# A token stage regrouped: tokens on all 128 partitions, a second norm without a centred copy, variance rows four to a column

## The diff under test

The second norm no longer makes a centred copy. Its variance is the mean of squares less the square of the mean, each summed from uncentred columns; the scaled but uncentred tokens go into the recurrence, whose input weight is multiplied by the centring matrix once at the start. The rows of the first and second norm lie in four blocks of 32 partitions by 98 columns instead of two of 64 by 196, and the spread takes one matmul of 392 columns against a masked wide copy instead of two of 196. The third norm and the logits go by groups of 512 tokens (7) instead of chunks of 392 (8). Routing columns hold 128 tokens each: 50 columns instead of 64 of 98, with 4 picks instead of 5 and 50 row stores instead of 64.

```diff
-NG = 2 * UNITS
+PT = 128
+BLOCKS_T = -(-CHUNKS * CW // PT)
+NG = 2 * BLOCKS_T
+RG = -(-BLOCKS_T // 4)
-PICKS = ((0, 13), (13, 26), (26, 39), (39, 52), (52, 64))
+PICKS = ((0, 13), (13, 26), (26, 39), (39, 50))
-LATE = 36
+LATE = 28
 ...
 def deviations(i, n, c):      # ScalarE
+            if n == 1:
+                act.wait_ge(mul_done[0].h, mul_done[0].upto(i, c + 1))
 ...
+            if n == 2:
+                nc.scalar.activation(sq_wide[:, c % 2, 0:wide_of(c)], bank(c % 2)[:, 0:wide_of(c)], ACT.Square
+                                     ).then_inc(sq_done[2].h, 1)
+                return
+            if n == 1:
+                nc.scalar.activation(by_window(sq[:, c % 2, :]), tT[c], ACT.Square, bias=lnb_c).then_inc(sq_done[n].h, 1)
+                return
 ...
+        def square_mean(i, grp):
 ...
+            nc.scalar.activation(mean_sq[:, grp, :], bank(grp)[:, 0:HQ], ACT.Square
+                                 ).then_inc(mean2_done.h, 1)
 ...
 def inverse_deviation(i, n, grp):      # VectorE
-            nc.vector.tensor_copy(rs_parts[:, grp, :], rs[:, grp, :]).then_inc(hi_part_done[n].h, 1)
+            nc.vector.tensor_copy(hi[:, grp, :].bitcast(F32R), rs[:, grp, :]).then_inc(hi_part_done[n].h, 1)
             dve.wait_ge(hi_part_done[n].h, hi_part_done[n].upto(i, grp + 1))
-            for lo in (32, 96):
-                low = rs_parts[lo:lo + 32, grp, :]
-                last = nc.vector.tensor_tensor(low, rs[lo:lo + 32, grp, :], low.bitcast(F32), ALU.subtract)
-            last.then_inc(parts_done[n].h, 1)
+            nc.vector.scalar_tensor_tensor(parts[:, grp, :].bitcast(F32R), hi[:, grp, :], neg_low, rs[:, grp, :],
+                                           ALU.mult, ALU.add).then_inc(parts_done[n].h, 1)
+            dve.wait_ge(parts_done[n].h, parts_done[n].upto(i, grp + 1))
+            nc.vector.tensor_tensor(rs_wide[:, grp], parts[:, grp, :].unsqueeze(1).broadcast_to([128, 4, HQ]),
+                                    blockmask.unsqueeze(2).broadcast_to([128, 4, HQ]), ALU.mult
+                                    ).then_inc(wide_done[n].h, 1)
+
+        def variance_left(i, grp):
+            dve.wait_ge(mean2_done.h, mean2_done.upto(i, grp + 1))
+            nc.vector.tensor_tensor(mean_sq[:, grp, :], bank(2 + grp)[:, 0:HQ], mean_sq[:, grp, :], ALU.subtract
+                                    ).then_inc(var1_done.h, 1)
 ...
 def scale(i, n, c):      # VectorE, second norm
-                nc.vector.tensor_tensor(z1[:, cols], dev[:, cols], r, ALU.mult).then_inc(mul_done[1].h, 1)
+                dve.wait_ge(mul_done[0].h, mul_done[0].upto(i, CHUNKS))
+                nc.vector.scalar_tensor_tensor(by_window(z1[:, cols]), tT[c], lnb_c, by_window(r), ALU.add, ALU.mult
+                                               ).then_inc(mul_done[1].h, 1)
 ...
 def centred(i, n, c):      # TensorE
-            elif n == 1:
-                pe.wait_ge(mul_done[0].h, mul_done[0].upto(i, c + 1))
-                mm(by_window(out), centre, tT[c], start=True, stop=True).then_inc(d_mm[1].h, 1)
 ...
 def variance(i, n, c):      # TensorE
-            for part in range(2):
-                last = mm(bank(2 + grp)[64 * part:64 * part + 64, 0:HC], mean_rows[:, lo:lo + 64],
-                          sq[:, c % 2, HC * part:HC * part + HC], start=(k == 0), stop=(k == GC - 1))
+            for part in range(4):
+                last = mm(bank(2 + grp)[32 * part:32 * part + 32, 0:HQ], stat,
+                          sq[:, c % 2, HQ * part:HQ * part + HQ], start=(k == 0), stop=(k == GC - 1))
+            if n:
+                for part in range(4):
+                    last = mm(by_window(bank(grp)[32 * part:32 * part + 32, 0:HQ]), stat,
+                              tT[c][:, 2 * part:2 * part + 2, :], start=(k == 0), stop=(k == GC - 1))
             last.then_inc(var_mm[n].h, 1)
 ...
+        def third_variance(i, g):
 ...
+            mm(bank(2)[0:32, 0:wide_of(g)], piece_rows[:, lo:lo + 32], sq_wide[:, g % 2, 0:wide_of(g)],
+               start=(g == 0), stop=(g == RG - 1)).then_inc(var_mm[2].h, 1)
 ...
 def spread_rows(i, n, c):      # TensorE
-            for part in range(2):
-                last = mm(bank(6 + c % 2)[:, HC * part:HC * part + HC], from_rows[:, 2 * (c % GC) + part, :],
-                          rs_parts[:, grp, :], start=True, stop=True)
-            last.then_inc(bc_mm[n].h, 1)
+            mm(bank(6 + c % 2)[:, 0:CW], from_rows[:, c % GC, :], rs_wide[:, grp].rearrange("p a b -> p (a b)"),
+               start=True, stop=True).then_inc(bc_mm[n].h, 1)
 ...
 def logits(i):      # TensorE
-            for c in range(CHUNKS):
-                lo, p = 16 * (3 - c // 2), 64 * (c % 2)
-                last = mm(bank(4)[p:p + 64, 0:CW], wr_rows[:, lo:lo + 64], t2[:, c * CW:c * CW + CW],
-                          start=(c < 2), stop=(c >= CHUNKS - 2))
+            for g in sorted(range(RG), key=lambda g: (g % 4, g)):
+                lo, p = 16 * (3 - g % 4), 64 * (g // 4)
+                last = mm(bank(4)[p:p + 64, 0:wide_of(g)], wr_rows[:, lo:lo + 64], t2[:, 4 * PT * g:4 * PT * g + wide_of(g)],
+                          start=(g % 4 == 0), stop=(g in (3, RG - 1)))
 ...
 def last_part(i):      # TensorE: first loop scales the first norm and sums the second, second loop runs the recurrence
-                if 2 <= k < CHUNKS + 2:
-                    centred(i, 1, k - 2)
                 if k >= 3:
                     variance(i, 1, k - 3)
 ...
-                if 3 <= k < CHUNKS + 3:
-                    centred(i, 2, k - 3)
-                if k >= 4:
-                    variance(i, 2, k - 4)
+                for g in range(RG):
+                    if last_chunk(g) + 3 == k:
+                        centred(i, 2, g)
+                for g in range(RG):
+                    if last_chunk(g) + 4 == k:
+                        third_variance(i, g)
```

More of the change, by code:

```diff
@@ L44 @@
 MLOADS = 7
-PREP_STEPS = 14
+PREP_STEPS = 15
 M_STEPS = 5
@@ L49 @@
 HC = CW // 2
+HQ = CW // 4
 WINDOW = 64 + 2 * GC - 2
+NARROW = 32 + 2 * GC - 2
 TOKENS = IMAGES * SIDE * SIDE
-NG = 2 * UNITS
+PT = 128
+BLOCKS_T = -(-CHUNKS * CW // PT)
+NG = 2 * BLOCKS_T
+RG = -(-BLOCKS_T // 4)
+REST = CHUNKS * CW - (BLOCKS_T - 1) * PT
+QN = -(-NG // 4)
 GROUPS = EXPERTS * (EXPERTS - 1) // 2
@@ L77 @@
 K_HALF = K_PAIR + 3
-CONSTS = K_HALF + 2
+K_NARROW = K_HALF + 2
+K_BLOCK = K_NARROW + NARROW
+K_LOW = K_BLOCK + 4
+K_PIECE = K_LOW + 1
+CONSTS = K_PIECE + 32 + 2 * RG - 2
 S_BACK = 0
[L80 to L83, removed]
+S_RANK = S_BACK + 128 * GC
+S_ONE = S_RANK + PT
+S_OWN = S_ONE + PT
+S_ID = S_OWN + PT
 STAGED = S_ID + NG
@@ L130, in steps_of_unit, with wide_of, last_chunk, in_group @@
     return range(0)
+def wide_of(g):
+    return min(4 * PT, CHUNKS * CW - 4 * PT * g)
+def last_chunk(g):
+    return (4 * PT * g + wide_of(g) - 1) // CW
+def in_group(g):
+    return min(8, NG - 8 * g)
+def late_by(c):
+    return min(4 * c, NG - LATE)
 def row_of(k):
@@ L151, in constants @@
             c[64 * j:64 * j + 64, K_MEAN + 2 * GC - 2 + 32 * copy + j] = 1.0 / CH
+    for j in range(2):
+        c[64 * j:64 * j + 64, K_PIECE + 2 * RG - 2 + j] = 1.0 / CH
+    for copy in range(2):
+        for j in range(2):
+            c[64 * j:64 * j + 64, K_NARROW + 2 * GC - 2 + 16 * copy + j] = 1.0 / CH
+    c[:, K_BLOCK:K_BLOCK + 4] = np.arange(128)[:, None] // 32 == np.arange(4)
+    c[:, K_LOW] = -((np.arange(128) % 32) // 16)
     for h in range(HEADS):
@@ L177, in staged @@
         for j in range(2):
-            for part in range(2):
+            for part in range(4):
                 for k in range(GC):
[L180 to L185, removed]
-    for n in range(NG):
-        q, u, m, r, j = n // 16, (n // 8) % 2, (n // 4) % 2, (n // 2) % 2, n % 2
-        s, w, t = p // TOK, 2 * q + j, p % TOK
-        c[0:ROWS2, S_ID + n] = (m * SIDE + (t // WS) * 8 + 4 * s + 2 * r + u) * SIDE + (t % WS) * 8 + w
+                    lo = S_BACK + 128 * k + 64 * j
+                    c[32 * part + 16 * copy + 2 * row_of(k) + j, lo:lo + 64] = 1
+    c[:, S_RANK:S_RANK + PT] = np.triu(np.ones((PT, PT)), 1) + PICK * np.eye(PT)
+    c[:, S_ONE:S_ONE + PT] = 1
+    c[:, S_OWN:S_OWN + PT] = PICK * np.eye(PT)
+    for n in range(NG):
+        col = PT * (n // 2) + np.arange(PT)
+        chunk, patch, t = col // CW, col % CW // TOK, col % TOK
+        m, r, u = chunk // 4, chunk // 2 % 2, chunk % 2
+        s, w = patch % 2, 2 * (patch // 2) + n % 2
+        c[:, S_ID + n] = (m * SIDE + (t // WS) * 8 + 4 * s + 2 * r + u) * SIDE + (t % WS) * 8 + w
     return c
@@ L228, in program @@
     centre = const[:, K_CENTRE:K_CENTRE + 128]
+    piece_rows = const[:, K_PIECE:K_PIECE + 32 + 2 * RG - 2]
     mean_rows = const[:, K_MEAN:K_MEAN + WINDOW]
+    mean_narrow = const[:, K_NARROW:K_NARROW + NARROW]
+    blockmask = const[:, K_BLOCK:K_BLOCK + 4]
+    neg_low = const[:, K_LOW:K_LOW + 1]
     headmask = const[:, K_HEAD:K_HEAD + HEADS]
-    rank = const[0:ROWS2, K_RANK:K_RANK + EXPERTS]
```

(84 more changed lines are left out.)

238 lines of the change are left out of this document (127 added, 111 removed).

## What the kernel has to compute

```python
# x: 32 images, 56 x 56, 64 channels -> 100352 tokens of 64
x = conv_attention_block(x)          # windowed attention, depthwise convs, silu FFN; then
xo = 0.5 * y + xo
x = (xo - mean(xo)) / sqrt(var(xo) + 1e-5) * ln_g + ln_b             # first norm
t = tokens(x)
z = (t - mean(t)) / sqrt(var(t) + 1e-5)                              # second norm
h = scan(lambda h, x: tanh(x @ W_ih.T + b + h @ W_hh.T), z)          # 512 steps, 16 sequences
t = t + h
xn = (t - mean(t)) * rsqrt(var(t) + 1e-5)                            # third norm
# xn -> router (8 experts, top 2) -> experts with gelu -> t + weighted sum
```

## Where the time went without the edit

| what | value |
| --- | --- |
| median of three runs | 4413.98 us |
| the profiled execution: its own time / its span | 4410.67 us / 4408.8 us |
| busy share PE / DVE / ACT / POOL | 88 / 65 / 53 / 61 % |
| row stores from GpSimd, `rows_scratch<-rows,pos_u` (98 rows each) | x1096, 983 ns each |
| row stores of phase 2, `out_y<-orow,ids` (128 rows each) | x896, 1043 ns each |
| stretch 3100 to 3150 us, after the last iteration | PE, DVE and ACT idle, GpSimd busy 31.07 us |

### Profiler output for the unedited kernel

How to read it: one execution, slowest core, us unless ns; L and a number is a source line. 1 busy time by engine, 2 the same in 40 slices (tenths; PEclk the granted TensorE clock), 3 DMA queues, 4 the chain that set the end, 5 groups by cost and what they waited for, 6 DMA issues and landing times.

```text
span 4408.8 us, 92805 instructions
## 1 busy us (share of the span) xinstructions
PE 3886.8 (88%) x29823; PEld 2529.0 (57%) x29823; DVE 2884.1 (65%) x7300; ACT 2356.4 (53%) x4519; POOL 2697.3 (61%) x3113
## 2 busy tenths in 40 slices
PE   4999999999999999999999999993299999999996
PEld 3665756657566576675766757651155555555553
DVE  4664756647666576664766756652288888888885
ACT  2454554554545545455454554541176666666664
POOL 3464666646655465664665546654377777777777
PEclk9999999999999999999999999995599999999998
DMA  4111211112111121121211211110122222222221
GB/s 103 28 33 28 58 36 38 41 31 56 37 37 43 32 54 37 36 47 32 50 37 35 57 27 44 38 33 14 37 81 75 77 74 76 76 76 76 75 67 28
DMA packets 499015, 216.24 MB, mean 49 GB/s; under 512 B 370755, under 2 KB 472632, under 8 KB 498538
## 3 DMA queue, kind: packets, MB, share of 16 engines
q1 hardware_dynamic: 434794, 157.05, 14.9%
q0 software_dynamic: 63744, 53.26, 4.2%
HBM read 91.70 MB, written 89.99 MB: 41 GB/s over the span
## 4 chain that ended last, share of the span: by engine, by line
PE 48%; DVE 18%; DMA 11%; issue 10%; ACT 6%; POOL 4%; SPq 2%; POOLq 1%; DVEq 0%; ACTq 0%
DMA out_y<-orow,ids 11%; PE banks L1548 5%; PE banks L1579 5%; PE banks L1561 3%; PE banks L1625 3%; PE banks L1611 3%; DVE weighed L1461 3%; POOL out_y L778 2%; PE banks L1527 2%; PE banks L1589 2%; PE banks L1533 2%; PE banks L1614 2%; DVE xrow L1450 2%; PE banks L1641 2%; DVE mx L1093 2%
## 5 line engine op out<-in xcount | busy, mean ns | idle before, releaser
L717 POOL DMA_INDIRECT rows_scratch<-rows,pos_u x1096 | 1077.1, 983 | 780.2 <-issue 657.5
L778 POOL DMA_INDIRECT out_y<-orow,ids x896 | 934.3, 1043 | 328.2 <-issue 299.9
L990 ACT ACTIVATE g<-banks,bst 128x512 f32<-128x512 f32 x896 | 565.5, 684 | 152.4 <-PE banks L1895 151.9
L822 ACT ACTIVATE probs<-probs 128x392 f32<-128x392 f32 x512 | 273.1, 536 | 634.8 <-DVE probs L1097 619.2
L686 POOL TENSOR_SCALAR k_heads<-k_sb,const 128x392 f32<-128x392 f32 x516 | 322.8, 638 | 415.4 <-issue 329.9
L1895 PE MATMUL banks<-xs,wst 128*128 128x512 f32 x1792 | 469.3, 404 | 37.5 <-issue 33.7
L1548 PE MATMUL banks<-k_heads,q_diag 128*128 128x196 f32 x2048 | 459.2, 347 | 21.5 <-issue 18.0
L1906 PE MATMUL banks<-g,w2st 128*64 128x512 f32 x1792 | 439.1, 611 | 0.0
L1895 PEld LDWEIGHTS banks<-xs,wst 128*128 128x128 f32 x1792 | 320.9, 189 | 129.0 <-issue 65.9
L697 POOL TENSOR_SCALAR v_heads<-v_tok,const 128x256 f32<-128x256 f32 x516 | 282.8, 569 | 167.5 <-DVE v_tok L1086 151.2
L1548 PEld LDWEIGHTS banks<-k_heads,q_diag 128*128 128x128 f32 x2048 | 325.4, 190 | 41.9 <-issue 24.0
(11 more groups left out here) (236 smaller groups left out, 7281.7 us busy)
## 6 DMA issues: line engine op xcount, KB each, us to landing
v_all<-v_tok SPq DMA_DIRECT2D x1032, 32.0 KB
rl<-rows_scratch SPq DMA_DIRECT2D x224, 136.0 KB
w2st<-in_W2pair SPq DMA_DIRECT2D x224, 128.0 KB
x_in<-in_x SPq DMA_DIRECT2D x272, 98.0 KB
rows_scratch<-pad SPq DMA_DIRECT2D x16, 1632.0 KB, 7.8
rows_scratch<-rows,pos_u POOLq DMA_INDIRECT x1096, 2.2
out_y<-orow,ids POOLq DMA_INDIRECT x896
rows_scratch<-pad SPq DMA_DIRECT2D x1, 4352.0 KB, 17.1
```

What stands on the lines that cost most here:

```text
L717: nc.gpsimd.indirect_dma_start(rows_dram, bass.IndirectOffsetOnAxis(ap=pos_u[:, col:col + 1], axis=0), rows[:, col, :], None, bounds_check ...
L778: nc.gpsimd.indirect_dma_start(out_rows, bass.IndirectOffsetOnAxis(ap=ids[:, k % 4, r:r + 1], axis=0), orow[:, k % 4, r, :], None, bounds_ ...
L990: nc.scalar.activation(g[:, k % 2, j, :], bank(j), ACT.Gelu, bias=bst[:, k % 2, j % 2, j // 2:j // 2 + 1]).then_inc(g_done.h, 1)
```

## Expected

TensorE was taken to bound the kernel where the change acts. About 11 us of 191 in each of 16 iterations, 176 us, plus 12 us of stores made 188; 174 were taken, giving 4240 us, range 4170 to 4325.

## On the chip

The edit saved 2.4% of the run time.

The kernel after takes 4312.73 us (median of 8 runs, 4309.17 to 4314.65), the kernel before 4417.03 us (median of 8); the ratio is 0.9762, with a 95% interval of 0.9751 to 0.9772. That is 104 us less where 174 us were forecast.

The account below looks back on a forecast made before the run.

Parts of the forecast that it names:

- First norm and gap, 2.3 us less: Before the first loop: halved reciprocal and shorter split save 1.3 us; the first norm's narrower sums save 1 us.
- First loop, 3.7 us less: Centring matmul gone, one spread of 392 columns, narrow sums side by side: a chunk needs some 1.1 us instead of 1.56.
- a lesser loss: TensorE's clock falls when it has gaps, as the first loop ran at 0.86 after the gap; no size given.
- Second loop, 1 us less: Eight spreads cheaper by 0.28 us each, half paid back by third sums that no longer run in pairs.
- Between the loops, 1 us less: The same halving of row work between first and second loop, less the new square and subtraction, gives 1 us.
- Attention, 3 us less: Seven transposes and six pick matmuls of about 0.25 us fewer, and less of VectorE at attention's end.
- The end, 12 us less: Last stores, running alone after phase 1, fall from 64 to 50 at about 1 us each.
- The way to end slower that the prediction named: First two norms' narrow sums cost 0.28 us each, not side by side: about 4450 us; chance of slower 0.07.

## Review

### Why the prediction was right in direction and too large

The forecast was 4240 us (4170 to 4325), 174 us less, from about 11 us saved in each of 16 iterations and 12 us at the end. Measured were 104 us, from 4.4 us an iteration and 27 us at the end. (An iteration was 182 us, not 191: the stretches that were added up there were longer than one period.)

The main cause of the gain is what became shorter in the first norm, its sums and TensorE's wait for its rows, not the missing centred copy; the end behind the last iteration gave another 27 us. The stage from the FFN to the first spread fell from 24.03 to 20.86 us, 51 us in 16 iterations: eight sums of 0.31 instead of 0.49 us make 1.4 us of it by the trace, and a run that put an unused matmul of 98 columns behind each sum and a second reciprocal into each row chain made the stage 1.55 us longer. The rest, some 1.8 us, goes with TensorE's wait for the first group's rows, 2.0 us before and nothing after. Two things shortened the chain of row work that it waited for, and no run separates them. The reciprocal takes 0.77 instead of 1.37 us on half the columns. And the split of the rows, which took some 2.9 us there before, had a copy on GpSimd beside it in every iteration; the same split took about 1.0 us in the first loop, where no copy ran, and in the kernel after the copy ends earlier. So the wait may have gone because the copy moved, and not because the rows are narrower. With the centred copy put back alone the kernel took 4298.6 us, not more than the 4312.7 without it.

The main cause of the shortfall is TensorE's clock, with the third norm's sums behind it. Seven unused matmuls in TensorE's gaps took the kernel from 4312.7 to 4253.4 us; the third norm's sums of 512 columns split over two column groups of the array took it to 4274.6; both together to 4227.9, under the forecast.

That the total fell inside the range is in part luck: an iteration saved 4.4 us instead of 11, and the end gave 15 us more than was counted. With the end as counted the time would be about 4328 us, above the range.

- **First norm and gap, 2.3 us less: the right way, too small.** Measured 3.2: 1.4 from the sums, priced at 1, and the rest from the wait in the gap, priced at 1.3. The four narrow pieces do run side by side: four of 98 columns take 0.31 us, two of 196 took 0.49. The Trainium skill says in "TensorEngine Tiling (Array Packing)", section "Theoretical Speedup", that a dimension of 32 or less gives up to four times. The trace agrees in kind: one such matmul took 0.98 us for 512 columns, so by our estimate 98 would take about 0.19 and four in a row 0.75, and four took 0.31, 2.4 times less.
- **First loop, 3.7 us less: the work was right, the time not.** Measured 2.2. The prediction said some 1.1 us a chunk; with the unused matmuls in the gaps and the clock at 1.00 it is 0.84 (the spread of 392 columns 0.37 of it, priced at 0.26), and the loop takes 10.97 us, 4.5 less than before. In the kernel as changed the granted clock was 0.74 and a chunk took 1.44. So leaving out the centred copy does pay once the clock holds: with the copy and the clock at 1.00 the loop took 12.91 us.
- **The clock as "a lesser loss", left out of the sum: the step that failed.** The row was there: before, the first loop ran at 0.86 after a gap. The change removed TensorE work in a stretch that then waits for VectorE: the second group's rows came 1.59 us late in the iteration shown, behind gaps of 0.37 and 0.63 us, and the clock fell from 2.4 to 1.2 GHz for half the loop (granted clock 0.74) and again for the start of the next (0.94). Filling the gaps is worth 59 us. The Trainium skill says in "TensorE: Matmul & The Clock Gate", section "Part 1: The HAM clock gate", that the throttled state is the default and activity releases it. The runs agree: more work gave 1.00 in place of 0.74, both with the copy back and with the unused matmuls.
- **Second loop, 1 us less: wrong sign.** Measured 2.3 more. The prediction took 0.28 us off each of eight spreads and let the third sums' lost pairing pay back half of it, 1.1 us. The spreads did not get cheaper: at full clock one of 392 columns takes 0.28 us to the start of the next matmul (1473.11 to 1473.39), and two of 196 took 0.31 (1506.69 to 1507.00), not the 0.54 that busy time over count had given. The sums cost more: six of 0.98 us against eight pairs of 0.49 are 2.0 us more. The slow start adds to it (first input matmuls 1.68 us instead of 0.93): in the run with an unused matmul behind each of the first norm's sums, where this loop is unchanged, it took 26.1 us in the ten iterations that kept the clock at 1.00, against 27.0.
- **Between the loops, 1 us less: nothing.** From the second norm's first spread to the recurrence it is 1.16 us against 1.13. Before, TensorE did not wait for the second norm's first rows, so a shorter chain had nothing to give there; now it waits 0.88 us for them (mean), as its sums end earlier.
- **Attention, 3 us less: 0.8, and a term was missing.** From the first attended unit to the convolution the time fell from 84.5 to 82.7 us. But the logits now go by 512 columns, where one group has no partner and another one of 64 columns: from their start to the first attended unit it took 16.8 instead of 15.8 us. The prediction had no term for that.
- **The end, 12 us less: 27.** The count took only the last 14 stores, at about 1 us. The late stores of the iteration before run alone there too: 92 stores became 72, one every 1.27 us, 25 us less; the routing pause between them, from store to store, fell from 31.7 to 26.8 us; around them 2 us were lost.

The way to end slower that the prediction named, narrow sums that don't run side by side, did not happen: a chunk's four took 0.31 us.

### What to carry to other kernels

Where TensorE is full, work taken from it is worth its time only if it stays full: before counting a saving, look for what it will wait for in its place, and if the stretch then has gaps, price the following matmuls at half clock too (here a chunk of 0.84 us took 1.44). A sum into few rows should keep its partners in other column groups when columns are regrouped: one of 512 columns alone took 0.98 us, the same columns as two of 256 side by side 0.56. Price a short matmul from its start to the start of the next, not from busy time over count. Read an experiment by stage as well as by total, since a change in one stage can move the clock's falls in others.

### What the runs showed of the hardware that was not expected

- Added matmuls made a kernel 59 us faster (4253.4 against 4312.7 us), and TensorE's clock fell although its longest single gap in the stretch shown was 1.59 us.
- The falls of the clock moved to other stages when work was added elsewhere. In the changed kernel the convolution stage takes 13.60 to 14.17 us where the granted clock is 1.00, and 14.65 to 14.88 at 0.88 or 0.89. It was 1.00 in 4 of 16 iterations of that kernel and in 13 of 16 with a matmul behind each of the first norm's sums and a second reciprocal in its row chains, work that lies in another stage: the stage went from 14.52 to 13.88 us in the mean, and the total rose by 6 us where the changed stage alone had risen by 25.
- Before the change, row work of 196 columns in the gap took longer than elsewhere in the same iteration: the cast 0.89 us against 0.26 in the first loop, the two subtractions 2.18 against 0.72. GpSimd's copy ran beside it from 1477.86 to 1482.04 us, and a copy ran beside that work in every other iteration too; the reciprocal took 1.38 us with or without the copy. The cause was not tried.
